# An adaLN block on eight cores: conv tiles by output third, reordered scores and transposes, gate rows read from PSUM

**Profiler page.** How to read it: one execution, slowest core, us unless ns; L and a number is a source line. 1 busy time by engine, 2 the same in 40 slices (tenths; PEclk the granted TensorE clock), 3 DMA queues, 4 the chain that set the end, 5 groups by cost and what they waited for, 6 DMA issues and landing times.

```text
span 72.0 us, 1372 instructions; the slowest of 8 cores (71.1 to 72.0 us)
## 1 busy us (share of the span) xinstructions
PE 61.0 (85%) x422; PEld 46.7 (65%) x422; DVE 56.1 (78%) x160; ACT 37.1 (51%) x127; POOL 32.9 (46%) x77
## 2 busy tenths in 40 slices
PE   3999999927999999999996999599999976599500
PEld 1334785917999998866463778469985964389400
DVE  1078384999958799979896696969999998997870
ACT  0664033053620247725999089985974424959500
POOL 5865833073799700000310548699546673604000
PEclk9999999997589999999999999999999999999998
DMA  0869999999999999999999977000000000000043
GB/s 0 267 114 303 255 298 359 299 295 311 370 322 323 321 373 353 305 332 313 330 365 314 244 158 235 26 0 0 0 0 0 9 0 0 0 0 0 0 178 113
DMA packets 4330, 13.47 MB, mean 187 GB/s; under 512 B 610, under 2 KB 1634, under 8 KB 3812
## 3 DMA queue, kind: packets, MB, share of 16 engines
q1 hardware_dynamic: 4032, 13.24, 59.1%
q10 hardware_dynamic: 292, 0.16, 0.7%
HBM read 12.87 MB, written 0.52 MB: 186 GB/s over the span
## 4 chain that ended last, share of the span: by engine, by line
PE 54%; DMA 13%; ACT 11%; DVE 8%; issue 3%; POOL 3%; SPq 2%; ACTq 0%; POOLq 0%
PE bank L899 14%; DMA cw<-conv_w 13%; PE bank L968 10%; PE bank L1045 5%; PE bank L982 5%; PE bank L1001 5%; PE bank L1032 4%; ACT h_hi L535 4%; ACT mod_area L511 4%; PE bank L1014 4%; PE bank L1056 3%; DVE xn L779 2%; PE bank L996 2%; DVE mod_area L617 2%; PE bank L1082 2%
## 5 line engine op out<-in xcount | busy, mean ns | idle before, releaser
L400 POOL TENSOR_TENSOR mod_area<-mod_area,row_inv 128x512 f32<-128x512 f32 x7 | 7.2, 1038 | 15.6 <-DVE row_inv L723 15.6
L899 PE MATMUL bank<-k_area,cw 128*128 128x128 f32 x72 | 10.9, 298 | 2.0 <-POOL k_area L357 1.9
L511 ACT ACTIVATE mod_area<-bank,neg_max 128x128 f32<-128x128 f32 x32 | 11.4, 396 | 1.0 <-DVE neg_max L719 1.0
L899 PEld LDWEIGHTS bank<-k_area,cw 128*128 128x128 f32 x72 | 9.9, 211 | 2.6 <-issue 2.0
L617 DVE SCALAR_TENSOR_TENSOR late_w<-late_w,bank 128x512 f32<-128x512 f32 x16 | 10.6, 675 | 0.1
L968 PE MATMUL bank<-c,w_qkv 128*128 128x256 f32 x32 | 7.7, 382 | 0.0
L511 ACT ACTIVATION_READ_ACCUMULATOR mod_area<-bank,neg_max 128x1 f32 x32 | 7.5, 236 | 0.0
L968 PEld LDWEIGHTS bank<-c,w_qkv 128*128 128x128 f32 x32 | 5.8, 190 | 1.8 <-issue 1.0
L869 PE MATMUL bank<-zeros 128*128 128x512 bf16 x14 | 5.9, 596 | 1.2 <-DVE zeros L630 1.2
L617 DVE SCALAR_TENSOR_TENSOR mod_area<-mod_area,bank 128x512 f32<-128x512 f32 x8 | 5.5, 683 | 1.4 <-DMA mod_area<-mod 1.4
L719 DVE TENSOR_REDUCE neg_max<-bank 128x4 f32<-128x512 f32 x8 | 5.2, 684 | 1.4 <-PE bank L1001 1.3
(11 more groups left out here) (124 smaller groups left out, 133.1 us busy)
## 6 DMA issues: line engine op xcount, KB each, us to landing
late_w<-mod_late SPq DMA_DIRECT2D x4, 1024.0 KB, 19.3
mod_area<-mod SPq DMA_DIRECT2D x4, 512.0 KB, 11.6
w_qkv<-wqkv SPq DMA_DIRECT2D x3, 512.0 KB, 15.5
cw<-conv_w SPq DMA_DIRECT2D x2, 576.0 KB, 10.6
cw<-conv_w SPq DMA_DIRECT2D x6, 192.0 KB, 13.5
xr<-x SPq DMA_DIRECT2D x2, 256.0 KB, 3.4
wo_w<-wo SPq DMA_DIRECT2D x1, 512.0 KB, 22.0
w<-ffn_w SPq DMA_DIRECT2D x1, 512.0 KB, 25.9
```

What stands on the lines that cost most here:

```text
L400: nc.gpsimd.tensor_tensor(p, p, row_inv[:, w, :].unsqueeze(2).to_broadcast((P, HB, P)), ALU.mult).then_inc(norm_done, 1)
L511: ins = nc.scalar.activation(prob[:, w // 2 % 2, (w % 2) * HB + k, :], heads_of(s_bank(w))[:, k, :], ACT.Exp, bias=neg_max[:, w, k:k + 1], ...
L899: return nc.tensor.matmul(conv_part(m, i), weights, ht[:, d, i, :], start=d == 0 and i == DIRECT0, stop=d == DT - 1, skip_group_check=True)
```

**Timings so far.**

| what | before |
|---|---|
| three timed runs | 74.15, 74.91, 79.66 us, median 74.91 |
| the profiled execution's own time | 74.16 us |
| its span on the slowest core (core 1), and on all cores | 72.0 us, 71.1 to 72.0 us |
| busy share TensorE / VectorE / ScalarE / GpSimd | 85% / 78% / 51% / 46% |
| mean granted clock, cores 0 to 7 | 0.973, 0.976, 1.0, 1.0, 0.986, 0.983, 0.985, 0.994 |
| granted clock of core 1, 16.6 to 19 us and 19 to 21 us | 0.65 and 0.57 |
| DMA | 13.47 MB, mean 187 GB/s, engines busy from 2 to about 44 us |

**Reference program.**

```
h = layernorm(x) * (1 + ca) + sa                 # sa, ca, ga, sb, cb, gb: silu(c) @ wmod, 512 wide each
h = conv1d(h, conv_w[3, 512, 384]) + conv_b      # 3 taps over tokens, padding SAME
q, k, v = split(h, 3)                            # 128 wide each, blocks of 128 tokens
q, k, v = q @ wq + bq, k @ wk + bk, v @ wv + bv  # 16 heads of 64
o = softmax(causal(q k^T / 8)) @ v               # inside each block of 128 tokens
x = x + ga' * ((o @ wo + bo) @ proj_w + proj_b)  # g' = sign(g) * max(|g|, 0.25)
h = layernorm(x) * (1 + cb) + sb
x = x + gb' * float16(h @ (weight * scales)^T)
```

**Patch.**

- The weights of conv tiles 2 and 3 lie side by side by third, in one tensor `cw2` and three loads of 384 KB. GpSimd sums the taps of thirds 0 and 1 for both tiles at once, VectorE those of third 2. TensorE takes third after third, both tiles each.
- After each of tiles 0 and 1, TensorE runs two matmuls on zeros into a free bank.
- The first gate's rows and the first transposes of the probabilities go ahead of the second scores; the fourth scores ahead of the fourth transposes, the fifth transposes ahead of the second outputs.
- The seventh copy of transposed probabilities moves from VectorE to ScalarE, as does the first block's second norm (`norm2_first`, with `norm_shift` from GpSimd). VectorE's dot products for late gates and GpSimd's `gate_bias` and `residual_bias(0)` change places in their queues.
- `gb_rows` is gone: VectorE multiplies by the second gate's rows from PSUM.

```diff
-            for d in range(WHOLE, DT):
-                for m in range(3):
-                    sp.dma_start(cw[:, d, m], conv_w[d, :, m]).then_inc(cw_part_in[third(d, m)], 16)
+            for m in range(3):
+                sp.dma_start(cw2[:, m], conv_w2[m]).then_inc(cw2_in[m], 16)
...
-            def weight_sums(d, m):
+            def weight_sums(m):
...
+                pool.wait_ge(cw2_in[m], 16)
+                nc.gpsimd.tensor_tensor(u_sum2[:, m], cw2[:, m, :, 0, :], cw2[:, m, :, 2, :], ALU.add).then_inc(u_summed, 1)
...
-            weight_sums(2, 0)
-            weight_sums(2, 1)
+            weight_sums(0)
             edge_terms(3)
             edges(3)
-            weight_sums(2, 2)
-            for m in range(3):
-                weight_sums(3, m)
+            weight_sums(1)
...
             normalise(3)
-            gate_bias()
             normalise(4)
             normalise(5)
+            gate_bias()
+            normalise(6)
             residual_bias(0)
-            normalise(6)
...
+            pool.wait_ge(rstd2, 1)
+            nc.gpsimd.tensor_scalar(norm_shift[:, :], mv[:, TB + 1, 0:1], rstd[:, TB + 1:TB + 2], -1.0, ALU.mult, ALU.mult).then_inc(norm_shift_done, 1)
...
+            def norm2_first():
+
+                act.wait_ge(rstd2, 1)
+                act.wait_ge(norm_shift_done, 1)
+                nc.scalar.activation(xn[:, 0, :], xr[:, 0, :], ACT.Identity, bias=norm_shift[:, :],
+                                     scale=rstd[:, TB + 1:TB + 2]).then_inc(xn2_first, 1)
...
+            prob_columns(6)
             prob_columns(7)
             outputs(3, 0)
             outputs(3, 1)
             y_out(1)
+            norm2_first()
...
-            act.wait_ge(gb_ready, 1)
-            nc.scalar.copy(gb_rows[:, :], bank[GB_BANK][:, :]).then_inc(gb_done, 1)
...
-            for d in range(WHOLE, DT):
-                for m in range(3):
-                    conv_weights_third(d, m)
+            for m in range(2):
+                dve.wait_ge(u_summed, m + 1)
+                summed_weights(m)
+            dve.wait_ge(cw2_in[2], 16)
+            nc.vector.tensor_tensor(u_sum2[:, 2], cw2[:, 2, :, 0, :], cw2[:, 2, :, 2, :], ALU.add).then_inc(u_step, 1)
+            dve.wait_ge(u_step, WHOLE + 1)
+            summed_weights(2)
...
-                nc.vector.tensor_tensor(gy[:, b, ns], y16[:, b, ns], gb_rows[:, ns], ALU.mult).then_inc(gy_done, 1)
+                dve.wait_ge(gb_ready, 1)
+                nc.vector.tensor_tensor(gy[:, b, ns], y16[:, b, ns], bank[GB_BANK][:, ns], ALU.mult).then_inc(gy_done, 1)
...
+                keep_clock(2, bank[d])
...
+            pe.wait_ge(cw2_in[0], 16)
             direct_products(2, 0)
-            direct_products(2, 1)
             summed_products(2, 0)
-            direct_products(2, 2)
-            summed_products(2, 1)
-            summed_products(2, 2)
-            for m in range(3):
+            direct_products(3, 0)
+            summed_products(3, 0).then_inc(conv_ready, 1)
+            for m in range(1, 3):
+                pe.wait_ge(cw2_in[m], 16)
+                direct_products(2, m)
                 direct_products(3, m)
-                summed_products(3, m)
+                summed_products(2, m)
+                summed_products(3, m).then_inc(conv_ready, 1)
...
-            scores(1)
             pe.wait_ge(v_done, 4)
             pe.wait_ge(gate_done, 1)
             rows_of(gates[:, 0, :], bank[GA_BANK]).then_inc(ga_ready, 1)
+            pe.wait_ge(q_done, JT)
             transpose_probs(0)
+            scores(1)
             transpose_probs(1)
             scores(2)
             pe.wait_ge(ga_done, 1)
             outputs(0)
             transpose_probs(2)
-
+            scores(3)
             transpose_probs(3)
-            scores(3)
+            transpose_probs(4)
             outputs(1)
-            transpose_probs(4)
```

More of the change, by code:

```diff
@@ L34, with adaln_block @@
                                                           10 + 3 * JT, 10 + 3 * JT + 2 * DT)
-def adaln_block(nc, x, x_halo, vecs, mod1, conv_w, wqkv, mod_late, wo, proj_w, proj_b, ffn_w, ffn_s, out):
+def adaln_block(nc, x, x_halo, vecs, mod1, conv_w, conv_w2, wqkv, mod_late, wo, proj_w, proj_b, ffn_w, ffn_s, out):
     with ExitStack() as ctx:
+        WHOLE = 2
         def sb(name, shape, dt=F32):
@@ L64, in views @@
             return cut
-        cw = sb("cw", [P, DT, 3, TAPS, W])
+        cw = sb("cw", [P, WHOLE, 3, TAPS, W])
+        cw2 = sb("cw2", [P, 3, DT - WHOLE, TAPS, W])
         mod_area = sb("mod_area", [P, DT * 2 * D])
@@ L75, in adaln_block @@
         kh, = views(k_area, (JT, NT))
-        u_minus, = views(q_area, (DT, 3, W))
-        u_sum = sb("u_sum", [P, DT, 3, W])
+        u_minus, u_minus2 = views(q_area, (WHOLE, 3, W), (3, DT - WHOLE, W))
+        u_sum, u_sum2 = sb("u_sum", [P, WHOLE, 3, W]), sb("u_sum2", [P, 3, DT - WHOLE, W])
         ht, = views(k_area, (DT, 4, P))
@@ L90, in adaln_block @@
         ga_rows = sb("ga_rows", [P, D])
-        gb_rows = sb("gb_rows", [P, D])
+        norm_shift = sb("norm_shift", [P, 1])
         xr = sb("xr", [P, TB, D])
@@ L143, in adaln_block @@
         mod1_in = [sem(f"mod1_in{d}") for d in range(DT)]
-        WHOLE = 2
         cw_in = [sem(f"cw_in{d}") for d in range(WHOLE)]
-        cw_part_in = [sem(f"cw_part_in{k}") for k in range(3 * (DT - WHOLE))]
+        cw2_in = [sem(f"cw2_in{m}") for m in range(3)]
         wqkv_in = [sem(f"wqkv_in{m}") for m in range(3)]
@@ L160, in adaln_block @@
         ga_ready, pwg_done, pbg_done = sem("ga_ready"), sem("pwg_done"), sem("pbg_done")
-        ga_done, gb_ready, gb_done = sem("ga_done"), sem("gb_ready"), sem("gb_done")
+        ga_done, gb_ready = sem("ga_done"), sem("gb_ready")
         st1, ag1, var1, rstd1, xn1_done = sem("st1"), sem("ag1"), sem("var1"), sem("rstd1"), sem("xn1_done")
@@ L179, in adaln_block @@
         st2, ag2, var2, rstd2, xn2_done = sem("st2"), sem("ag2"), sem("var2"), sem("rstd2"), sem("xn2_done")
+        norm_shift_done, xn2_first = sem("norm_shift_done"), sem("xn2_first")
         t2_ready, t2v_ready, h2_hid = sem("t2_ready"), sem("t2v_ready"), sem("h2_hid")
@@ L193, in blk @@
             return slice(b * P, (b + 1) * P)
-        def third(d, m):
-            return 3 * (d - WHOLE) + m
         def o_cols(b):
@@ L357, in edges @@
                 nc.gpsimd.tensor_tensor(e, e, edge_t[:, d, :], ALU.add).then_inc(edge_done, 1)
-            def weight_sums(d, m):
-                pool.wait_ge(cw_part_in[third(d, m)], 16)
-                nc.gpsimd.tensor_tensor(u_sum[:, d, m], cw[:, d, m, 0, :], cw[:, d, m, 2, :], ALU.add).then_inc(u_summed, 1)
+            def weight_sums(m):
+                pool.wait_ge(cw2_in[m], 16)
+                nc.gpsimd.tensor_tensor(u_sum2[:, m], cw2[:, m, :, 0, :], cw2[:, m, :, 2, :], ALU.add).then_inc(u_summed, 1)
             def causal_mask():
@@ L637, in conv_weights, with summed_weights @@
                 nc.vector.tensor_tensor(cw[:, d, :, 1, :], u_sum[:, d], cw[:, d, :, 1, :], ALU.add).then_inc(u_done, 1)
[L639 to L644, removed]
+            def summed_weights(m):
+                dve.wait_ge(cw2_in[m], 16)
+                nc.vector.tensor_tensor(u_minus2[:, m], u_sum2[:, m], cw2[:, m, :, 1, :], ALU.subtract).then_inc(u_done, 1)
+                nc.vector.tensor_tensor(cw2[:, m, :, 1, :], u_sum2[:, m], cw2[:, m, :, 1, :], ALU.add).then_inc(u_done, 1)
             def norm1_statistics(b):
@@ L777, in gated @@
                 dve.wait_ge(y16_done, 1 + b + n)
-                dve.wait_ge(gb_done, 1)
-                nc.vector.tensor_tensor(gy[:, b, ns], y16[:, b, ns], gb_rows[:, ns], ALU.mult).then_inc(gy_done, 1)
+                dve.wait_ge(gb_ready, 1)
+                nc.vector.tensor_tensor(gy[:, b, ns], y16[:, b, ns], bank[GB_BANK][:, ns], ALU.mult).then_inc(gy_done, 1)
             def last_add(b, n, ns, done):
@@ L807, in _ @@
             inverses(1)
-            late_dot(SCALE2, 1)
+            prob_columns(0)
             maxima(2)
             maxima(3)
-            prob_columns(0)
             prob_columns(1)
@@ L814, in _ @@
             maxima(4)
+            maxima(5)
             inverses(3)
-            maxima(5)
             prob_columns(2)
             inverses(4)
+            late_dot(SCALE2, 1)
+            prob_columns(3)
+            maxima(6)
+            inverses(5)
+            maxima(7)
+            prob_columns(4)
+            inverses(6)
             late_dot(SCALE2, 2)
[L820 to L823, removed]
+            prob_columns(5)
             late_dot(SCALE2, 3)
@@ L826, in _ @@
             nc.vector.tensor_scalar(scale2[:, :], modc[:, SCALE2, :], 1.0, None, ALU.add).then_inc(scale2_done, 1)
[L827 to L830, removed]
             inverses(7)
             last_normalise()
-            late_dot(GATE2, 1)
-            prob_columns(6)
+            late_dot(GATE2, 0)
             scale_ffn()
@@ L837, in _ @@
             norm2_variance(0)
```

(45 more changed lines are left out.)

**Effect.** Run time went up by 0.96%.

| what | before | after |
|---|---|---|
| runs beside each other on one chip | 73.56, 73.73, 74.15, 74.91, 79.66 us | 74.34, 74.72, 74.85, 75.00, 79.82 us |
| median | 74.15 us | 74.85 us |
| profiled execution, time / span of the slowest core | 74.16 / 72.0 us | 74.85 / 73.0 us |

The ratio after to before is 1.0096, with a 95% interval of 1.0058 to 1.0134: the change made the kernel 1.0% slower.

The account below looks back on a forecast made before the run. Attention was taken as a TensorE, ScalarE and GpSimd chain with short waits, the tail as ScalarE then VectorE. Gains 0.1 + 0.5 + 0.5 = 1.1 us, off the middle of 74.15 and 74.91, gave 73.4 us, range 72.3 to 74.5.

Parts of the forecast that it names:

- The step that failed first: Convolution: zeros win back the low clock, the late start of summed products spends it; a gain of 0.1 us.
- this way to the slower side: Convolution: new gap near 20 to 21.4 us lowers one core's clock, giving 75.4 us; slower by over 2% had 0.07.
- Scores ahead: Attention: fourth scores before fourth transposes start exponentials about 0.6 us earlier; 0.5 us is left at the last outputs.
- attention and tail together: Rest of the kernel after the convolution: 0.5 us from the scores and 0.5 us from the tail.
- Tail: Kernel end: the 0.59 us ScalarE gate-row copy goes, VectorE reads PSUM at the same rate; a gain of 0.5 us.
- neutral: Tail: moving the first second-norm to ScalarE while TensorE projects was to cost or gain nothing.
- Late start of the summed products: Convolution: wide thirds delay VectorE's sums to near 21.4 us; 22 products then take 4.9 us, to about 26.3 us.

**Why the prediction was wrong.**

It forecast 73.4 us, a gain of 1.1 us; the change cost 0.7 us (74.85 us against 74.15 beside it). The main cause has two parts. The time is that of the slowest core, and in each of the four executions of the changed kernel that took 74.34 to 75.00 us this was a core whose granted clock had fallen (mean 0.973 to 0.977, spans of 72.5 to 73.2 us, where the median core at full clock had 71.25). Such falls happened before too, but on fewer cores, and they cost less there. And the gain that should have paid for them, about 0.9 us on every core, was lost because VectorE waited for GpSimd. With both put right, by matmuls on zeros in two waits of TensorE and by two GpSimd operations moved one place ahead, the kernel took 72.31, 72.97 and 73.44 us, and the kernel before beside it 73.80 to 74.91.

**The step that failed first: the low clock was taken for a cost that matmuls on zeros would win back, and the convolution was given a gain of 0.1 us.** Before, two of eight cores ran at about 0.6 from 16.6 to 21 us, in tile 1 of the convolution. There the next weights were late anyway: these cores ended the convolution at 26.3 to 26.4 us, and the others at 25.0 to 26.2 us. In all six profiled kernels that had zeros after tiles 0 and 1 that stretch did not come back, on 48 cores; no run had the zeros alone, so that they removed it is likely and not isolated. But then TensorE waited 0.91 us for the first wide sum (busy 1.0 to 1.2 of the 2 us from 19 to 21 on seven cores, where it had been 1.7 to 2.0), and after that it has work without a break: on 5 of the 32 profiled cores of the four kernels that kept this gap the clock was at 0.57 to 0.89 in the stretches from 21 to 26.5 us, and their convolution ended at 27.4 to 28.6 us instead of about 26. With four matmuls on zeros in the gap it was 0 of 16 cores. The prediction named this way to the slower side and put it at 2 us and 75.4 us; the fallen core did lose 1.9 us (27.4 against 25.5 us), and the time came to 74.85. It gave an end that slow 7%, and it should have given the fall itself much more: one core of eight is enough, since the slowest core is the metric.

**The feed-forward was not thought of.** The waits there were taken as unchanged. With the reordered attention, and no zeros in the feed-forward, 7 of 32 profiled cores had a clock of 0.50 to 0.85 in the stretches from 63 to 67 us, and took 47.2 to 47.3 us from the end of the convolution to the end where others took 45.6 (one of them, with the GpSimd order changed, 46.3 against 44.7). Without that part of the change 0 of 16 fell there; with five matmuls on zeros in its waits, 0 of 16. The matmuls on zeros in the convolution gap alone left it: low cores were as frequent as before that edit (16 of 72), now in the feed-forward, and the time was 1.004 of before. Only with both sets of zeros and the GpSimd order put right did the clock hold: 1 of 36 cores below 0.98. The Trainium skill says in "TensorE: Matmul & The Clock Gate", section "HAM oscillation — how this bites in real kernels", that in a matmul kernel waits for data between stretches of matmuls made each next stretch start at the lower clock. The traces agree in part: each of the five falls after 21 us followed the wait, and none came where it was filled, but 27 of 32 cores had the wait and kept their clock.

**Scores ahead: right in mechanism, cancelled in size.** The step said that the fourth scores, run during a wait for GpSimd, would start the last exponentials 0.6 us earlier and leave 0.5 us at the last outputs. On a core at full clock they did start 0.59 us earlier (48.02 against 48.61 us), 0.48 us when counted from its first q and k product. Yet the last scaling of probabilities started 0.54 us later (52.79 against 52.25), and the last outputs 0.33 us later (54.98 against 54.65). Ahead of that scaling in VectorE's queue now stood an add on 4 columns that took 1.11 us, since GpSimd was in a 1.27 us add of its own and VectorE's ended with it (52.67 and 52.65 us). With two GpSimd operations moved one place ahead, and nothing else, the add took 0.17 us and the stretch from the first q and k product to the last scaling 26.31 us, against 27.26 with the change and 26.61 before. The whole rest of the kernel shrank from 45.6 to 44.7 us on four of the seven cores that kept their clock there, and to 45.1 to 45.4 us on three; the prediction had 1.0 us for attention and tail together. The Trainium skill, "SBUF — State Buffer", section "Who interferes with whom", states the rule: the two engines share a pair of ports, some VectorE forms, such as `tensor_scalar` in its fast modes or two inputs from SBUF, need it, and whoever comes second is blocked until the first is through. The trace agrees twice more: the product of weights and scales ended 1.08 us behind a GpSimd add before (54.07 + 1.31 against 53.02 + 1.28) and 1.09 us behind it after (54.01 + 1.92 against 53.56 + 1.28).

**Tail: the saved copy was real and already spent.** The ScalarE copy of the gate rows (0.59 us) was gone, and VectorE read the rows from PSUM in the time it had needed from SBUF (0.69 us for 512 columns). From the second norm's output for the first block to the end of the span core 3 took 11.06 us instead of 11.55, the 0.5 us of the forecast. But that output began 0.54 us later on the same core (60.19 against 59.65 us): 0.34 of it was there at the second block's output of attention, behind the late scaling, and 0.20 came with the first norm on ScalarE, which waited 0.29 us for GpSimd's shift value. So "neutral" was wrong for that move by 0.2 us.

**Late start of the summed products: two errors of opposite sign.** Forecast were 21.4 us for the start and 26.3 us for the end of the convolution. They started at 19.6 to 20.7 us: on the core that was last, the 384 KB part was there at 18.95 us, not 19.7. The stretch behind was forecast at 4.9 us for 22 products, from a row read as 15 products in 3.36 us; that row has 28 matmuls, which are 14 products, and 3.36 / 14 x 22 is 5.3 us. Measured were 5.2 us at full clock (20.69 to 25.87 us). The eight cores ended the convolution at a median of 25.5 us, before at 25.9, so at full clock the late start did not spend what the fill won. On another chip the two forms of the convolution ended about alike (medians of eight cores: 25.8 us with the old one, 26.1 with the new one alone), so the stage is near neutral as forecast, but for the cores whose clock fell.

**How firm this is.** That the low clock and VectorE's wait together explain the outcome is shown by the kernel with both sets of zeros and the GpSimd order. It was not run with both sets of zeros and the old order, so what the order does for the clock is open. Which cores fall, and why a fall kept out of the convolution came back in the feed-forward, is not settled; eight cores per trace are few. How the cost divides is not settled either. The convolution part alone had a ratio of 0.998 (0.988 to 1.007), the rest alone 1.005 (0.999 to 1.012), but both leave out slower executions, most of them with a fallen core; with these the medians are 75.5 and 75.2 us against 74.6, a hint at a cost in each half.

**What to carry to other kernels.**

A kernel whose time is that of the slowest of eight cores pays for a clock fall on any of them, so before closing one wait of TensorE ask what the next wait precedes: here a fall in front of late data cost 0.6 us, the same fall in front of back-to-back products about 2 us. Filling one wait did not remove the fall from the kernel; look at the next wait, and at every core.

When a small VectorE instruction takes far more than its size asks, compare its end with the end of GpSimd's instruction at that moment. Here the wait was inside its duration and in no idle column, and the order of GpSimd's queue was the whole cure for it.

**What the runs showed of the hardware that was not expected.**

- VectorE's `tensor_scalar` on 128x4 took 0.17 us beside an idle GpSimd and 1.11 to 1.14 us behind a 1.27 us GpSimd `tensor_tensor`, on eight cores, and ended within 0.04 us of the GpSimd instruction.
- The same fall of the granted clock, to a mean of about 0.976 over the span, cost 0.6 us in a stretch that waits for weights, 1.5 us in the feed-forward and about 2 us in the last two conv tiles.
- On cores that run the same program with TensorE busy alike (1.02 and 1.08 of 2 us from 19 to 21), one kept the full clock and another fell to 0.69.
